# Layer 2's edge stage: VectorE takes a group's maximum before its counts, ScalarE copies layer 1's messages last in a step

## The chip, the cores and the metric

One core of one Trainium2 chip runs the whole program. The time is the device time of that core in microseconds (us); lower is better. Kernels are compared by the median of their runs.

## What is computed

A graph of N = 50000 nodes and E = 25000 edges (sorted by `dst`), 96 features a node, 32 an edge. Two edge convolutions, then one attention layer, each followed by a residual and a layer norm:

```python
def _egnn_conv(x, src, dst, edge_attr, W_msg, W_edge, W_root, b):
    msg = x[src] @ W_msg + edge_attr @ W_edge
    agg = jax.ops.segment_max(msg, dst, num_segments=x.shape[0])
    agg = jnp.where(jnp.isneginf(agg), 0.0, agg)
    return agg + x @ W_root + b
c1 = leaky_relu(_egnn_conv(X, ...layer 1...))
c2 = leaky_relu(_egnn_conv(c1, ...layer 2...))
x  = layernorm(x + c2)
x  = layernorm(x + attention(x, src, dst))   # softmax weights summed per src
```

The stage in question needs c1 only at the sources of the edges: it builds c1[src], the messages of layer 2 from it, and their maximum along runs of equal `dst`.

## The kernel before, in words

Edges are cut into 49 groups of 512 (GE), each of 4 tiles of 128. The program has four stages one after the other: layer 1's edge stage (up to 299 us), **layer 2's edge stage** (299 to 897 us, the one that changes), a stage over nodes and edges together with the attention (to about 1850 us), and the last normalization. Semaphores written out by hand order the engines; within an engine the program order holds. Tiles are two or three deep: `wait(..., g - 1)` stands for "the buffer is free".

In layer 2's edge stage step g of the loop does, by engine (names are semaphores, lines are of the kernel before):

- **POOL** (lines 507 to 522) issues four indirect gathers of group g from `m1_table` into `m1_got` (line 474, a helper), and then four indirect scatters, here called puts, of group g - 2 from `m12` into `node_table` (line 518). The puts wait for both halves of `m12`: `c_rows_made` and `c_m1_copied`. The gathers wait for `c_root_done` of group g - 2, since `m1_got` is three deep.
- **PE** (from line 1001) multiplies x[src] by the root weights (line 1007), adds the gathered maxima to the same bank (line 1010, `c_root_done`), transposes x for group g + 1 (line 1016), transposes back the maxima of group g - 1 (line 1023, `c_back_done`), computes the messages of layer 2 (line 1030, `c_msg_done`) and the second root product (line 1034, `c_root2_done`).
- **ACT** scales the root sum by the slope (line 583, `c_sloped`), copies the transposed x (line 587), copies layer 1's messages from `kept_c` into one half of `m12` (line 592, `c_m1_copied`), and the maxima of group g - 1 into the other (line 593, `c_rows_made`).
- **DVE** counts for each edge the equal sources that came earlier (line 774, four instructions, 128 to 512 wide; result `earlier`, used only after the loop), takes the larger of the root sum and its sloped copy, which finishes leaky ReLU and so c1 (line 780, `c_c1T_made`), scans the running maximum of the messages (line 785, `c_max_done`), and overwrites `kept_c` with the second root product (line 789, `c_root2_made`).
- **SP** (lines 401 to 422) loads each group's rows of `src_line`, `cut_line` and edge attributes, copies x into `node_table`, zeroes `sum_table`, and stores layer 2's maxima.

Line 789 of group g overwrites the tile of `kept_c` that line 592 reads, so it waits for `c_m1_copied` at g + 1. In ACT's program that copy of group g stands in step g + 1:

```python
for g in range(-1, G + 1):
    u, b = g % 2, g - 1
```

Of the kernel before, what the change touches and what calls it, by code (L numbers as in the profile page):

```python
# [7 lines left out]
ALU = mybir.AluOpType  # L8
# [12 lines left out]
def wait(eng, s, value):  # L21

    if value > 0:
        eng.wait_ge(s, value)


def turn(ring, g, each):

    n = len(ring)
    return ring[g % n], (g // n + 1) * each if g >= 0 else 0  # L30


def gnn_program(nc, x, x_columns, attr_columns, src_take, dst_take, src_match, dst_match, dst_next, src_line,
# [4 lines left out]
    N, D = x.shape  # L38
    DE, EP = attr_columns.shape
    TILES = EP // P  # L40
    G = TILES // TG
    GE = TG * P
# [29 lines left out]
    with ctx:  # L72
# [3 lines left out]
        def sem(name):  # L76
            return ctx.enter_context(nc.semaphore(name))

        def ring(name, n=2):
            return [sem(f"{name}_{u}") for u in range(n)]  # L80

        bank = [ctx.enter_context(nc.psum_tensor(f"bank{i}", [P, 512], F32)) for i in range(8)]
# [72 lines left out]
        c1T = carve(2, GE)  # L155
        m12 = carve(3, TG, 2 * D)
# [47 lines left out]
        def group_c(g):  # L204
            return kept_c[:, g * TG:(g + 1) * TG, :]
# [45 lines left out]
        c_m1_copied = sem("c_m1_copied")  # L251
# [4 lines left out]
        c_sloped = sem("c_sloped")  # L256
        c_c1T_made = sem("c_c1T_made")
# [6 lines left out]
        c_stored = ring("c_stored", 3)  # L264
        c_put = ring("c_put", 3)
# [69 lines left out]
        PUT = 16 * TG  # L335
        LOADS = 16

        def wait_all(eng, sems, each, n=G):

            for u, s in enumerate(sems):  # L340
                eng.wait_ge(s, each * len(range(u, n, len(sems))))
# [218 lines left out]
        def _(act):  # L560
# [3 lines left out]
            for g in range(G + 1):  # L564
                u, b = g % 2, g - 1
# [11 lines left out]
            for g in range(-1, G + 1):  # L577
                u, b = g % 2, g - 1
                if 0 <= g < G:
                    wait(act, c_root_done, g + 1)  # L580
                    wait(act, c_msg_done, g - 1)
                    wait(act, c_root2_done, g - 1)
                    nc.scalar.activation(c1T[0:D, u, :], bank[2 + 4 * u][0:D, 0:GE], ACT.Copy, scale=SLOPE).then_inc(c_sloped, 1)  # L583
                if g + 1 < G:
                    wait(act, c_xT_done, g + 2)
                    wait(act, c_root_done, g)
                    nc.scalar.copy(featT[0:D, 1 - u, :], bank[1 - u][0:D, 0:GE]).then_inc(c_xT_made, 1)
                if b >= 0:
                    wait(act, c_back_done, b + 1)
                    wait(act, *turn(c_put, b - 3, PUT))  # L590
                    wait(act, *turn(c_stored, b - 3, 16))
                    nc.scalar.copy(m12[:, b % 3, :, 0:D], group_c(b)).then_inc(c_m1_copied, 1)  # L592
                    nc.scalar.copy(m12[:, b % 3, :, D:2 * D], bank[5 + 2 * (b % 2)][:, 0:TG * D].rearrange(  # L593
                        "p (j d) -> p j d", d=D)).then_inc(c_rows_made, 1)

            wait_all(act, c_put, PUT)
            wait_all(act, c_stored, 16)
# [71 lines left out]
            for g in range(LAST + 1):  # L669
                u = g % 2  # L670
# [11 lines left out]
        def _(dve):  # L682
# [32 lines left out]
            for g in range(G + 1):  # L715
                u, b = g % 2, g - 1
# [50 lines left out]
            link(nc.vector.memset(top[0:D, 1, GE - 1:GE], 0.0))  # L767
            for g in range(G):
                u = g % 2
                wait(dve, *turn(c_row_in, g, 16))  # L770
                wait(dve, c_counted, g)
                for j in range(TG):
                    t, lo = g * TG + j, GE - (j + 1) * P
                    counted = nc.vector.scalar_tensor_tensor(
                        matched[:, j, lo:GE], src_row[:, u, 0:GE - lo], src_f[:, t:t + 1], before[:, lo:GE],
                        ALU.is_equal, ALU.mult, accum_out=earlier[:, t:t + 1])
                counted.then_inc(c_counted, 1)
                root = bank[2 + 4 * u][0:D, 0:GE]
                wait(dve, c_sloped, g + 1)
                nc.vector.tensor_tensor(c1T[0:D, u, :], root, c1T[0:D, u, :], ALU.max).then_inc(c_c1T_made, 1)  # L780
                wait(dve, *turn(c_cut_in, g, 16))
                wait(dve, c_msg_done, g + 1)
                wait(dve, c_back_done, g - 1)
                wait(dve, c_max_done, g)
                nc.vector.tensor_tensor_scan(top[0:D, u, :], cut[0:D, u, :], bank[3][0:D, 0:GE],  # L785
                                             top[0:D, 1 - u, GE - 1:GE], ALU.add, ALU.max).then_inc(c_max_done, 1)
                wait(dve, c_root2_done, g + 1)
                wait(dve, c_m1_copied, g + 1)
                nc.vector.tensor_tensor(group_c(g),  # L789
                                        bank[4][:, 0:TG * D].rearrange("p (j d) -> p j d", d=D),  # L790
                                        b2[:, None, :].to_broadcast([P, TG, D]), ALU.add).then_inc(c_root2_made, 1)
# [133 lines left out]
            for g in range(LAST + 2):  # L925
                u, b = g % 2, g - 1
# [245 lines left out]
```

## Time and profile before

| | |
|---|---|
| runs | 2035.64, 2038.02, 2039.34 us; median 2038.02 |
| profiled execution | 2040.08 us, its span 2038.3 us |
| busy share of the span | PE 70%, POOL 67%, DVE 63%, ACT 42% |
| layer 2's edge stage | first gather at 300.21 us, last put issued at 897.45 us |

The span is from the first to the last instruction; the time of the execution holds 1.78 us around it. A row of the timeline gives the start, the length, the engine, the line and what ended the idle time before it. "Issue" as the reason means that the engine waited for nothing that the profile shows. DMA instructions of POOL show how long POOL worked on the issue, not how long the data moved.

### The profile page before, as it was taken

The page shows a single profiled execution, that of the slowest core. Times are in us where ns is not written, and L with a number is a line of the kernel's source. Part 1 is how long each engine was busy: PE and PEld are TensorE (multiplying, and loading weights), DVE is VectorE, ACT ScalarE, POOL GpSimd, SP SyncE. Part 2 cuts the span into 40 slices and gives each one's busy share as a digit, 9 for nine tenths or more (in the row PEclk, how much of TensorE's full clock was granted, in tenths as well). Part 3 has the DMA queues.
Part 4 walks back from the last instruction along what each step waited for, and adds up shares of the span by engine and source line. Part 5 has one row for each costly group of instructions (what it writes and reads, how often), then busy time and mean ns, then how long its engine had stood idle before and what let it go on. Part 6 is the DMA issues. An engine that isn't in the chain of part 4 may idle for free.

```text
span 2038.3 us, 26714 instructions
## 1 busy us (share of the span) xinstructions
PE 1418.5 (70%) x7940; PEld 1074.5 (53%) x7940; DVE 1283.8 (63%) x4634; ACT 865.6 (42%) x1849; POOL 1365.6 (67%) x1215
## 2 busy tenths in 40 slices
PE   4666665666666666648988898899889889980000
PEld 3444444444444444436777777777777777760000
DVE  5777782333333333337777777777787787765997
ACT  1111111111111111115656665665565566564898
POOL 7777715666666666655777777787777777754342
PEclk8777776666666666659999999999999999995555
DMA  8999978777777777736666666666666666544675
GB/s 234 292 293 290 293 237 186 183 177 174 176 183 174 176 181 178 174 104 175 147 158 163 149 148 154 157 149 142 162 156 138 157 162 145 141 89 130 237 239 174
DMA packets 322964, 365.79 MB, mean 179 GB/s; under 512 B 159531, under 2 KB 252163, under 8 KB 322821
## 3 DMA queue, kind: packets, MB, share of 16 engines
q1 hardware_dynamic: 256965, 276.91, 44.9%
q0 software_dynamic: 65856, 87.18, 24.8%
q8 instruction: 64, 1.05, 0.2%
q14 instruction: 79, 0.65, 0.1%
HBM read 236.59 MB, written 146.56 MB: 188 GB/s over the span
## 4 chain that ended last, share of the span: by engine, by line
DVE 32%; PE 16%; issue 4%; ACT 2%; DMA 1%; POOL 1%; DVEq 0%; SPq 0%; ACTq 0%; POOLq 0%
DVE arena L805 8%; PE bank L1101 7%; DVE arena L919 3%; PE bank L1047 3%; DVE arena L833 2%; PE bank L1050 2%; PE bank L1061 2%; PE bank L1057 2%; DVE arena L879 2%; DVE arena L903 1%; DVE arena L836 1%; DVE arena L906 1%; DVE arena L828 1%; DVE kept_x L836 1%; DVE kept_c L848 1%
## 5 line engine op out<-in xcount | busy, mean ns | idle before, releaser
L474 POOL DMA_INDIRECT arena<-m_table,ptr x392 | 397.7, 1015 | 121.3 <-issue 121.3
L546 POOL DMA_INDIRECT sum_table<-arena,put_sum x196 | 310.4, 1584 | 99.5 <-issue 56.5
L518 POOL DMA_INDIRECT node_table<-arena x196 | 207.4, 1058 | 142.7 <-ACT arena L593 96.8
L474 POOL DMA_INDIRECT arena<-node_table,dst_t x196 | 188.9, 964 | 82.3 <-issue 49.1
L583 ACT ACTIVATE arena<-bank 96x512 f32<-96x512 f32 x49 | 29.1, 594 | 478.8 <-PE bank L1010 478.8
L474 POOL DMA_INDIRECT kept_x<-x,arena x196 | 188.6, 962 | 60.0 <-issue 59.4
L1030 PE MATMUL bank<-arena 128*96 128x512 f32 x98 | 98.1, 1104 | 185.6 <-DVE arena L780 185.6
L601 ACT ACTIVATE arena<-bank 96x512 f32<-96x512 f32 (+1 forms) x294 | 153.1, 538 | 145.3 <-PE bank L1050 78.0
L828 DVE TENSOR_TENSOR arena<-bank,arena 96x512 f32<-96x512 f32 x147 | 99.6, 677 | 163.3 <-ACT arena L601 163.3
L1061 PEld LDWEIGHTS bank<-w2r,arena 97*128 97x128 f32 x1176 | 151.5, 192 | 93.1 <-DVE arena L828 66.2
L1050 PEld LDWEIGHTS bank<-ident,arena 128*96 128x96 f32 x1176 | 148.8, 167 | 87.6 <-issue 84.5
L789 DVE TENSOR_TENSOR kept_c<-bank,arena 128x384 f32<-128x384 f32 x49 | 27.3, 558 | 262.1 <-ACT arena L592 262.1
L1101 PE MATMUL bank<-arena 128*128 128x100 f32 x980 | 149.2, 319 | 53.0 <-DVE arena L879 53.0
L1061 PE MATMUL bank<-w2r,arena 97*128 97x96 f32 x1176 | 156.8, 276 | 37.3 <-DVE arena L828 37.3
L1101 PEld LDWEIGHTS bank<-arena 128*128 128x128 f32 x980 | 140.2, 230 | 65.6 <-DVE arena L879 65.6
L1047 PE MATMUL bank<-arena,w1r 97*96 97x512 f32 x294 | 159.8, 625 | 0.0
L1050 PE MATMUL bank<-ident,arena 128*96 128x128 f32 x1176 | 156.5, 277 | 2.3 <-DMA arena<-node_table 2.3
L677 ACT ACTIVATE arena<-arena 128x96 f32<-128x96 f32 x400 | 145.9, 452 | 13.3 <-DVE arena L943 13.3
L554 POOL TENSOR_TENSOR arena<-arena 128x1536 f32<-128x1536 f32 x25 | 69.7, 2787 | 101.6 <-DVE arena L933 101.6
L785 DVE TENSOR_TENSOR_SCAN arena<-arena,bank 96x512 f32<-96x512 f32 x49 | 62.5, 1276 | 105.4 <-issue 104.1
L977 PE MATMUL bank<-arena 98*128 98x130 bf16 x392 | 66.4, 260 | 89.0 <-DVE arena L721 89.0
L1030 PEld LDWEIGHTS bank<-arena 128*96 128x96 f32 x98 | 19.1, 255 | 197.4 <-DVE arena L780 197.4
(137 smaller groups left out, 3402.5 us busy)
## 6 DMA issues: line engine op xcount, KB each, us to landing
arena<-node_table SPq DMA_DIRECT2D x98, 576.0 KB, 4.7
node_table<-arena SPq DMA_DIRECT2D x49, 768.0 KB
arena<-src_line SPq DMA_DIRECT2D x98, 256.0 KB, 4.0
sum_table<-arena SPq DMA_DIRECT2D x51, 400.0 KB, 6.6
arena<-sum_table SPq DMA_DIRECT2D x48, 400.0 KB, 3.8
arena<-cut_line SPq DMA_DIRECT2D x98, 192.0 KB, 4.4
arena<-x_columns SPq DMA_DIRECT2D x98, 192.0 KB, 3.8
node_table<-x SPq DMA_DIRECT2D x48, 384.0 KB, 6.1
```

The lines of the kernel that those rows point to most:

```text
L474: return pool.indirect_dma_start(out=into, out_offset=None, in_=table, in_offset=bass.IndirectOffsetOnAxis(ap=idx, axis=0)).then_inc(done, 16)
L518: pool.indirect_dma_start(out=node_table, in_=m12[:, b % 3, j, :], in_offset=None, out_offset=bass.IndirectOffsetOnAxis(ap=put_agg[:, t:t ...
L546: pool.indirect_dma_start(out=sum_table, in_=sums[:, b % 2, j, :], in_offset=None, out_offset=bass.IndirectOffsetOnAxis(ap=put_sum[:, t:t ...
L601: return nc.scalar.activation(into, of, ACT.Copy, scale=SLOPE).then_inc(done, 1)
L677: made = nc.scalar.activation(last_out[:, u, r, :], last_pre[:, u, r, :], ACT.Identity, scale=last_rstd[:, u, r:r + 1], bias=last_shift[:, ...
L805: measured = nc.vector.bn_stats(into[:, at + r, :], rows[:, r, :])
L828: nc.vector.tensor_tensor(c1, bank[k % 2][0:D, :], c1, ALU.max).then_inc(u_c1T_made, 1)
L1030: nc.tensor.matmul(bank[3][0:D, 0:GE], wcat[1][:], c1T[:, u, :], start=True, stop=True).then_inc(c_msg_done, 1)
L1047: nc.tensor.matmul(into[0:D, :], w1r[:], unit_xT[0:D + 1, k % 2, :], start=True, stop=False)
L1050: done = nc.tensor.matmul(into[0:D, r * P:(r + 1) * P], raw[k % RAW][:, r, 0:D], ident[:], start=False, stop=(r == TG - 1))
L1061: done = nc.tensor.matmul(into[:, r * D:(r + 1) * D], unit_c1T[0:D + 1, k % 2, r * P:(r + 1) * P], w2r[:], start=False, stop=(r == TG - 1))
L1101: done = nc.tensor.matmul(bank[7][:, t * DV:(t + 1) * DV], same[:, at:at + P], vals[:, a, :], start=(a == t), stop=(a == TG - 1))
```

## The change

On DVE the instruction of line 780 goes ahead of the four counts of the same group. On ACT the copy of layer 1's messages is made for group g in step g, as the step's last instruction, in place of group g - 1 in the middle of the step. No instruction is added or removed.

```diff
@@ scalar, loop of layer 2's edge stage
                 if b >= 0:
                     wait(act, c_back_done, b + 1)
-                    wait(act, *turn(c_put, b - 3, PUT))
-                    wait(act, *turn(c_stored, b - 3, 16))
-                    nc.scalar.copy(m12[:, b % 3, :, 0:D], group_c(b)).then_inc(c_m1_copied, 1)
                     nc.scalar.copy(m12[:, b % 3, :, D:2 * D], bank[5 + 2 * (b % 2)][:, 0:TG * D].rearrange(
                         "p (j d) -> p j d", d=D)).then_inc(c_rows_made, 1)
+                if 0 <= g < G:
+                    wait(act, *turn(c_put, g - 3, PUT))
+                    wait(act, *turn(c_stored, g - 3, 16))
+                    nc.scalar.copy(m12[:, g % 3, :, 0:D], group_c(g)).then_inc(c_m1_copied, 1)
@@ vector, loop of layer 2's edge stage
             for g in range(G):
                 u = g % 2
+                root = bank[2 + 4 * u][0:D, 0:GE]
+                wait(dve, c_sloped, g + 1)
+                nc.vector.tensor_tensor(c1T[0:D, u, :], root, c1T[0:D, u, :], ALU.max).then_inc(c_c1T_made, 1)
                 wait(dve, *turn(c_row_in, g, 16))
                 wait(dve, c_counted, g)
...
                 counted.then_inc(c_counted, 1)
-                root = bank[2 + 4 * u][0:D, 0:GE]
-                wait(dve, c_sloped, g + 1)
-                nc.vector.tensor_tensor(c1T[0:D, u, :], root, c1T[0:D, u, :], ALU.max).then_inc(c_c1T_made, 1)
                 wait(dve, *turn(c_cut_in, g, 16))
```

How the instructions stand, on the two engines that the change touches. DVE before, one step in the middle of layer 2's edge stage, behind the last instruction of the step ahead of it (in these rows "arena" holds nearly every tile: 128x128 to 128x512 are the four counts, the 96x512 row of `TENSOR_TENSOR` is the maximum, the 96x512 row below it is the scan):

```order
L789 TENSOR_TENSOR kept_c<-bank,arena 128x384 [waits c_m1_copied,c_root2_done]
L774 SCALAR_TENSOR_TENSOR arena<-arena,src_f 128x128 [waits c_counted,c_row_in_1]
L774 SCALAR_TENSOR_TENSOR arena<-arena,src_f 128x256
L774 SCALAR_TENSOR_TENSOR arena<-arena,src_f 128x384
L774 SCALAR_TENSOR_TENSOR arena<-arena,src_f 128x512
L780 TENSOR_TENSOR arena<-bank,arena 96x512 [waits c_sloped]
L785 SCALAR_TENSOR_TENSOR arena<-arena,bank 96x512 [waits c_back_done,c_max_done,c_msg_done,c_cut_in_1]
```

DVE now, from the maximum to the scan of one step:

```order
L773 TENSOR_TENSOR arena<-bank,arena 96x512 [waits c_sloped]
L778 SCALAR_TENSOR_TENSOR arena<-arena,src_f 128x128 [waits c_counted,c_row_in_1]
L778 SCALAR_TENSOR_TENSOR arena<-arena,src_f 128x256
L778 SCALAR_TENSOR_TENSOR arena<-arena,src_f 128x384
L778 SCALAR_TENSOR_TENSOR arena<-arena,src_f 128x512
L786 SCALAR_TENSOR_TENSOR arena<-arena,bank 96x512 [waits c_back_done,c_max_done,c_msg_done,c_cut_in_1]
```

The maximum stands ahead of the counts; the scan and the overwrite of `kept_c` keep their places behind them.

ACT before, one step and the start of the next:

```order
L583 ACTIVATE arena<-bank 96x512 [waits c_root2_done,c_msg_done,c_root_done]
L587 COPY arena<-bank 96x512 [waits c_root_done,c_xT_done]
L592 COPY arena<-kept_c 128x4x96 [waits c_stored_1,c_put_1,c_back_done]
L593 COPY arena<-bank 128x4x96
L583 ACTIVATE arena<-bank 96x512 [waits c_root2_done,c_msg_done,c_root_done]
```

ACT now:

```order
L583 ACTIVATE arena<-bank 96x512 [waits c_root2_done,c_msg_done,c_root_done]
L587 COPY arena<-bank 96x512 [waits c_root_done,c_xT_done]
L590 COPY arena<-bank 128x4x96 [waits c_back_done]
L595 COPY arena<-kept_c 128x4x96 [waits c_stored_2,c_put_2]
L583 ACTIVATE arena<-bank 96x512 [waits c_root2_done,c_msg_done,c_root_done]
```

The copy from `kept_c` (line 592, now 595) has moved behind the copy of the maxima (line 593, now 590), and it is the copy of the next group.

## Rows read from the trace of the kernel before

**Rows 1.** The page: busy time of each engine, share of the span

```profile
PE 1418.5 (70%) x7940; PEld 1074.5 (53%) x7940; DVE 1283.8 (63%) x4634; ACT 865.6 (42%) x1849; POOL 1365.6 (67%) x1215
```

**Rows 2.** Waits from 340 to 895 us: who waited, total us, times, longest

```profile
DVE kept_c L789 <- ACT arena L592: 252.3, 47, 6.2
POOL node_table L518 <- ACT arena L593: 86.7, 47, 5.9
```

**Rows 3.** Timeline of one step, PE, ACT, DVE: start, us, engine, line [idle before]

```profile
701.49 1.92 PE L1010 MATMUL bank<-ident,arena 128*96 128x128 f32 x8
703.20 1.06 PE L1016 MATMUL bank<-ident,kept_x 128*96 128x128 f32 x4
703.44 0.59 ACT L583 ACTIVATE arena<-bank 96x512 f32<-96x512 f32 x1 [9.95 <-PE bank L1010]
704.05 0.85 PE L1023 MATMUL bank<-ident,arena 96*128 96x96 f32 x4
704.93 0.51 ACT L592 COPY arena<-kept_c 128x384 f32<-128x384 f32 x1
705.35 0.47 ACT L593 COPY arena<-bank 128x384 f32<-128x384 f32 x1
705.55 0.56 DVE L789 TENSOR_TENSOR kept_c<-bank,arena 128x384 f32<-128x384 f32 x1 [5.84 <-ACT arena L592]
706.02 0.34 DVE L774 SCALAR_TENSOR_TENSOR arena<-arena,src_f 128x128 bf16<-128x128 int32 x1
706.23 1.01 POOL L518 DMA_INDIRECT node_table<-arena  x1 [2.11 <-ACT arena L593]
707.24 0.75 DVE L774 SCALAR_TENSOR_TENSOR arena<-arena,src_f 128x512 bf16<-128x512 int32 x1
707.91 0.68 DVE L780 TENSOR_TENSOR arena<-bank,arena 96x512 f32<-96x512 f32 x1
708.64 2.02 PE L1030 MATMUL bank<-arena 128*96 128x512 f32 x2 [3.75 <-DVE arena L780]
710.46 1.86 PE L1034 MATMUL bank<-w2r,arena 96*128 96x96 f32 x8
710.76 1.27 DVE L785 TENSOR_TENSOR_SCAN arena<-arena,bank 96x512 f32<-96x512 f32 x1 [2.17 <-issue]
712.11 1.92 PE L1007 MATMUL bank<-arena,w1r 97*96 97x512 f32 x2
713.82 1.68 PE L1010 MATMUL bank<-ident,arena 128*96 128x128 f32 x8
715.53 0.59 ACT L583 ACTIVATE arena<-bank 96x512 f32<-96x512 f32 x1 [9.71 <-PE bank L1010]
```

**Rows 4.** Timeline of POOL over one step: puts, then gathers, then puts

```profile
502.93 1.01 POOL L518 DMA_INDIRECT node_table<-arena  x1 [1.85 <-ACT arena L593]
504.25 1.30 POOL L518 DMA_INDIRECT node_table<-arena  x1 [0.30 <-issue]
505.85 0.97 POOL L518 DMA_INDIRECT node_table<-arena  x1 [0.30 <-issue]
...
508.40 0.98 POOL L474 DMA_INDIRECT arena<-m_table,ptr  x1 [0.30 <-issue]
...
512.20 0.94 POOL L474 DMA_INDIRECT arena<-m_table,ptr  x1 [0.30 <-issue]
515.23 1.01 POOL L518 DMA_INDIRECT node_table<-arena  x1 [2.08 <-ACT arena L593]
```

**Rows 5.** Timeline of POOL: the first put, the last gather, the last put

```profile
323.85 1.01 POOL L518 DMA_INDIRECT node_table<-arena  x1 [8.70 <-ACT arena L593]
...
870.43 0.94 POOL L474 DMA_INDIRECT arena<-m_table,ptr  x1 [0.30 <-issue]
...
896.48 0.97 POOL L518 DMA_INDIRECT node_table<-arena  x1 [0.30 <-issue]
```

**Rows 6.** Gathers of line 474, 340 to 895 us: us from issue to landing

```profile
DMA to landing us min/median/max: 3.9/5.4/7.7
```

**Rows 7.** DMA issues at the stage's start, 300 to 320 us: count, median us to landing

```profile
arena<-m_table,ptr POOLq DMA_INDIRECT x12, 8.5
```

## The prediction

> **What bounds the kernel now.** I read the page first: no engine is busy beyond 70% [rows 1], so the average names no bound and the stage must be read by itself. Only layer 2's edge stage is touched. Its waits come next: DVE sits 252 us ahead of line 789 until ACT's copy of line 592, and POOL 87 us ahead of its puts until ACT's copy of line 593 [rows 2]. The timeline of one step shows the ring that these waits form [rows 3]. ACT slopes group g (703.44). Then come its other copies; line 592 at 704.93 releases line 789 of group g - 1 on DVE (705.55), which has been idle 5.84 us. Behind line 789 the four counts run from 706.02 to 707.91, and only then comes the maximum (707.91), for which PE has been idle 3.75 us. PE then runs lines 1030, 1034, 1007 and 1010 without a gap and releases ACT at 715.53. From 703.44 to 707.91, 4.47 us, the ring is inside ACT and DVE, though the maximum needs nothing but the slope.
>
> Beside the ring stands POOL. One POOL step in [rows 4] takes 515.23 - 502.93 = 12.30 us, and 2.08 us of it is idle. 0.30 us of gap stands ahead of every POOL instruction, also where nothing is waited for, so 1.78 us are a true wait. The rest, **10.52 us**, is what POOL needs: 5.47 for four puts (508.40 - 502.93) and 5.05 for four gathers.
>
> The mean step is read from the ends [rows 5]: from the first put at 323.85 to the last gather of that step is 9.27 us (512.20 - 502.93), and the last gather of the stage, 45 steps later, starts at 870.43. (870.43 - 323.85 - 9.27) / 45 = **11.94 us**.
>
> **The change, part by part.**
>
> DVE's order. The counts' 1.89 us and the wait for line 789 leave the way between slope and maximum. At the stage's first step, and in every step if the new order holds, the maximum starts as soon as the slope is done: 0.63 us from slope start to maximum start (0.59 and a hand-over, estimated from the length of line 583). From maximum start to line 1030 is 0.73 us. So PE's own ring becomes: line 1010 start to slope 1.71, 0.63, 0.73, line 1030 1.82, line 1034 1.65, line 1007 1.71, each from start to start in [rows 3]: 8.25 us. The two transposes on PE stand in the same place; in this step they end at 704.90, 3.41 us behind line 1010's start, against 1.71 + 0.63 + 0.73 = 3.07, so where PE runs this slowly the ring is 8.6 us. The counts themselves now lie beside line 1030: 1.89 us of counts against its 2.02 us, so the scan, which needs line 1030's result, starts at about the same distance. The counts' result is read only behind the loop. I cost them at nothing; if the cover fell short by their whole length, the scan, and with it the SP loads that wait for it, would be 1.9 us later, and the scan's next reader on PE, line 1023, is a whole step away.
>
> ACT's order. Line 592 moves behind line 593 and serves the next group. Two effects. The maxima of group g - 1 are copied 0.42 us earlier (705.35 - 704.93), and the puts with them. And line 789 of group g finds its copy made in step g itself, about 2.6 us behind the slope, when line 1034, its other input, ends only about 4.8 us behind the slope. So it runs in its own step and does not sit ahead of the next maximum. Without this half, line 789 would still stand ahead of the maximum and wait for ACT's third copy. What the copy itself newly waits for: the puts and the store of group g - 3 must have landed, one group nearer than before in ACT's program. POOL issues those puts ahead of the gathers of group g, and step g on PE cannot start without these gathers, so the wait is over when ACT comes to it. Behind it on ACT stands only the next slope, over 5 us away. Cost: nothing.
>
> PE (8.25 to 8.6) and POOL (10.52) now race, and **POOL is the longer**. POOL's order is gathers g, puts g - 2, gathers g + 1, puts g - 1. Will its data be there in time? Count from the start t of the last gather of group g. It lands at t + 5.4 in the median [rows 6], line 1010 to slope takes 1.71, and from slope to puts 2.79 us pass now (706.23 - 703.44), 2.37 without line 592. The puts of group g - 1 can go at t + 9.5. POOL comes to them at t + 0.94 + 0.30 + 10.52 = t + 11.8. It does not wait in the median, and just not at the longest landing seen, 7.7 us.
>
> The sum. The first put of the stage moves 0.42 up, to 323.4. Then 9.27 and 45 steps of 10.52 bring the last gather to 806.1, against 870.43: **64.3 us**. The tail: now the last put starts 26.05 and ends 27.0 us behind the last gather's start (896.48 + 0.97 - 870.43). After the change the puts of group 47 go at 9.5 (the sum above), end 5.47 later at 15.0, and those of group 48, ready by about 13.7 (slope at 7.1, then 0.63, 0.73, 1.82 and 0.30 to the scan, 1.27, transposes 0.9, copy 0.5 and hand-over 0.4), end at 20.2: **6.8 us** less. Together 71.1 us, and the later stages wait for the last put and keep their length. 2040.08 - 71.1 = 1969.0 us against the profiled execution's own time. That execution was 2.06 us above the median of the runs, so for the median I say **1967 us**.
>
> The uncertain size is POOL's 10.52. One put, the second, takes 1.30 us where the next takes 0.97 [rows 4], and in [rows 3] the second put falls on the 512-wide count and the maximum. The counts will fall on other POOL instructions. If none is hit, a step is 10.19 us: 45 x 0.33 = 15 us more gain, 1952. If two are hit, it is 10.85, and the time 1982. I keep 10.52, the value measured with the same five DVE instructions beside POOL.
>
> Here a rule speaks against the change. The Trainium skill, page "SBUF — State Buffer", section on SBUF's two separate sides, says that a DVE operation with two SBUF inputs and a GpSimd operation that reads SBUF exclude each other for the whole instruction. By that rule each count could hold POOL for its full length. The trace does not bear it out in full: all four counts fall on puts today and lengthen one by 0.33 us.
>
> A second page decides how POOL is read. "Perfetto Trace Analysis", section "GPSIMD Engine Instruction", says to take start-to-start spacing and not the reported length. The trace agrees as far as it goes: the 0.30 us gaps never close. By lengths alone POOL would need 8.3 us a step and PE would be the bound.
>
> **The rivals.**
>
> (a) The gathers land late. A faster pace puts the same bytes into less time. If the longest landing L decides, two steps take L + 13.35 us (0 to landing, 4.08 to the puts, 9.27 to the last gather two groups on). L = 7.7 gives 10.52, L = 8.5 gives 10.93, and 45 x 0.41 = 18 us less gain: 1985. For it: 8.5 us is the median at the stage's start [rows 7]. Against: that is the start-up burst. Chance 7%.
>
> (b) The same mechanism, and **slower**: the step passes 11.94 only where L passes 10.5. L = 11.2 would give 12.28, 45 x 0.34 = 15 us more: 2053. Against it: in the steady part no gather took over 7.7, and a slower pace would itself relieve the DMA engines. Chance 3%.
>
> (c) The counts hold POOL in full, also slower: 10.19 + 1.89 = 12.08 us a step, 6 us more: 2044. Against: the 0.33 of today. Chance 2%.
>
> (d) POOL's gaps are no need of its own and close under pressure; then PE's 8.6 us decide, and 45 x 3.34 = 150 us plus the tail go: about 1881. Against: the gap is there ahead of every gather, while POOL is late. Chance 2%.
>
> (e) The change does not free the maximum: line 789, or the load of the source row ahead of the counts, holds DVE anyway, and the step stays 11.94. Chance 2%: the row loads are issued two steps ahead.
>
> **How the numbers follow.** POOL sets the pace (10.19 to 10.85 a step): 84%, time 1952 to 1982. The range takes in the two bounds and most of (a): 1950 to 1990. About 0.2% (4 us) can be told from no change. Faster: 84 + 7 + 2 = 93%. Same: (e), 2%. Slower: (b) and (c), 5%.
>
> **What would show it.** Right: POOL's puts wait for nothing beyond the 0.30 us gap; steps of 10.2 to 10.9 us; the maximum 0.6 us behind the slope; PE idle ahead of line 1010 for gathers in place of line 1030 for DVE; line 789 in its own step, waiting for line 1034. Wrong: puts that still wait for ACT in most steps (a, b), counts or POOL instructions clearly longer than today (c), or a last put that is not about 71 us earlier.

## The result and the profile after

| | before | change |
|---|---|---|
| median of 6 runs | 2037.62 us (2035.64 to 2044.45) | 1993.54 us (1989.77 to 1998.35) |
| ratio, 95% interval | | 0.9779 (0.9759 to 0.9800) |
| profiled execution | 2040.08 us, span 2038.3 us | 1998.35 us, span 1996.6 us |

The change is faster by 44 us. 71 were forecast, and 1993.5 us lies just outside the range of 1950 to 1990. The profiled execution of the change is the slowest of its six; it is 41.7 us faster than the one before.

Busy time on the page of the profile after, which answers to [rows 1]; POOL has become busier by 29 us though it executes the same instructions:

```profile
PE 1328.1 (67%) x7940; PEld 1014.8 (51%) x7940; DVE 1280.7 (64%) x4634; ACT 867.3 (43%) x1849; POOL 1394.7 (70%) x1215
```

Waits of the change from 340 to 850 us (who waited for whom: total us, times, longest), which answer to [rows 2]; lines 773, 778, 786, 790, 590 and 595 of the changed kernel are 780, 774, 785, 789, 593 and 592 of the one before, and PE's lines 1008 to 1035 are one lower there:

```profile
DVE arena L773 <- ACT arena L583: 315.6, 46, 13.0
...
PE bank L1011 <- DMA arena<-m_table,ptr: 221.5, 40, 10.9
...
PE bank L1031 <- DVE arena L773: 8.3, 15, 0.8
...
POOL node_table L518 <- ACT arena L590: 2.8, 4, 1.4
...
DVE kept_c L790 <- PE bank L1035: 0.3, 1, 0.3
```

PE's wait for the maximum before, from 340 to 895 us:

```profile
PE bank L1030 <- DVE arena L780: 177.2, 46, 4.1
```

The ring of waits is gone as forecast. DVE no longer waits ahead of the overwrite of `kept_c` (252 us before), PE hardly waits for the maximum (8 us in place of 177), but for gathers, and POOL's puts wait for ACT 2.8 us in all, which includes the usual gaps (87 us before). POOL sets the pace. (TensorE's mean granted clock from 340 to 850 us rose too, from 0.64 to 0.75, but PE waits for gathers now; `dve_only` below, with 0.66 to 0.67 there, has the shorter step.) Only POOL's own need is wrong, and the timeline of one step shows how. POOL and DVE, with the ACT and PE instructions around them (start, us, engine, line):

```profile
600.84 0.59 ACT L583 ACTIVATE arena<-bank 96x512 f32<-96x512 f32 x1 [9.26 <-PE bank L1011]
601.20 0.96 POOL L474 DMA_INDIRECT arena<-m_table,ptr  x1 [0.30 <-issue]
601.47 0.69 DVE L773 TENSOR_TENSOR arena<-bank,arena 96x512 f32<-96x512 f32 x1 [7.43 <-ACT arena L583]
602.08 0.34 DVE L778 SCALAR_TENSOR_TENSOR arena<-arena,src_f 128x128 bf16<-128x128 int32 x1
602.21 2.02 PE L1031 MATMUL bank<-arena 128*96 128x512 f32 x2
602.34 0.48 DVE L778 SCALAR_TENSOR_TENSOR arena<-arena,src_f 128x256 bf16<-128x256 int32 x1
602.47 2.38 POOL L474 DMA_INDIRECT arena<-m_table,ptr  x1 [0.30 <-issue]
602.75 0.61 DVE L778 SCALAR_TENSOR_TENSOR arena<-arena,src_f 128x384 bf16<-128x384 int32 x1
603.29 0.74 DVE L778 SCALAR_TENSOR_TENSOR arena<-arena,src_f 128x512 bf16<-128x512 int32 x1
604.33 1.28 DVE L786 TENSOR_TENSOR_SCAN arena<-arena,bank 96x512 f32<-96x512 f32 x1 [0.28 <-issue]
605.15 0.94 POOL L474 DMA_INDIRECT arena<-m_table,ptr  x1 [0.30 <-issue]
```

The maximum starts 0.63 us behind the slope, and PE follows 0.74 later, as in the sum. But the gather that starts at 602.47, inside the run of counts, takes 2.38 us in place of 0.94. It ends at 604.85, 0.82 us behind the end of the last count (603.29 + 0.74 = 604.03). A step later the same law:

```profile
613.43 0.34 DVE L778 SCALAR_TENSOR_TENSOR arena<-arena,src_f 128x128 bf16<-128x128 int32 x1
...
614.10 2.11 POOL L474 DMA_INDIRECT arena<-m_table,ptr  x1 [0.30 <-issue]
...
614.65 0.74 DVE L778 SCALAR_TENSOR_TENSOR arena<-arena,src_f 128x512 bf16<-128x512 int32 x1
```

614.10 + 2.11 = 616.21, and the last count ends at 615.39: 0.82 again. Laying every DMA instruction of the stage against its run of counts gives rows like these (start behind the run's start, length, end behind the run's end):

```
+0.18   0.98   -0.79      starts from +0.1 to about +0.35 us are let through
+0.39   2.38   +0.82
+0.68   2.10   +0.83
+1.01   1.82   +0.88
+1.47   1.30   +0.81
```

An instruction that starts between about +0.36 us and the run's end is **held until the run is over** and then needs its remaining 0.8 to 0.9 us. Six that start close to the run's start, from 0.14 us ahead of it to 0.10 behind, are lengthened a little, to 1.06 to 1.34 us, and end 0.8 us behind the first, 128-wide count. The kernel before obeys this too. Its second put starts at 707.54, when the run has 0.45 us left (its counts start at 706.02 and the last, at 707.24, takes 0.75 us [rows 3]), and so it loses the 0.33 us that the prediction took for the price of the whole run:

```profile
707.54 1.30 POOL L518 DMA_INDIRECT node_table<-arena  x1 [0.31 <-issue]
```

The first put and the counts were both released by ACT's copies, 0.2 us apart, in nearly every step; so one put was let through and the other came late, in 43 of 45 steps. Now the counts follow PE's pace and the puts and gathers follow POOL's, and the two drift past each other.

The ends of the stage, POOL only, which answer to [rows 5]:

```profile
325.37 1.82 POOL L518 DMA_INDIRECT node_table<-arena  x1 [10.62 <-ACT arena L590]
...
336.59 0.94 POOL L474 DMA_INDIRECT arena<-m_table,ptr  x1 [0.30 <-issue]
...
839.05 0.95 POOL L474 DMA_INDIRECT arena<-m_table,ptr  x1 [0.30 <-issue]
...
855.62 0.97 POOL L518 DMA_INDIRECT node_table<-arena  x1 [0.30 <-issue]
```

(839.05 - 336.59) / 45 = 11.17 us a step, against 11.94 before and 10.52 forecast. In these 45 steps 52 of 360 DMA instructions are longer than 1.05 us and together 40.0 us too long; real idle time is 1.5 us. With the 10.2 us a step that POOL takes in the kernels without counts below, 10.2 + 40.0/45 + 1.5/45 = 11.1.

### The profile page after: what moved, and what is told of

It is laid out like the page before. It is cut to its first block, busy times and chain, and to the rows that moved or that the text cites. A ratio compares the mean times of both kernels' runs of the same rounds, so it can differ in the third digit from the quotient of the medians.

```text
span 1996.6 us, 26714 instructions
## 1 busy us (share of the span) xinstructions
PE 1328.1 (67%) x7940; PEld 1014.8 (51%) x7940; DVE 1280.7 (64%) x4634; ACT 867.3 (43%) x1849; POOL 1394.7 (70%) x1215
## 3 DMA queue, kind: packets, MB, share of 16 engines
q8 instruction: 64, 1.05, 0.2%
## 4 chain that ended last, share of the span: by engine, by line
DVE 32%; PE 17%; issue 4%; ACT 2%; DMA 1%; POOL 1%; DVEq 0%; SPq 0%; ACTq 0%; POOLq 0%
DVE arena L806 8%; PE bank L1102 8%; DVE arena L920 3%; PE bank L1048 3%; DVE arena L834 3%; PE bank L1051 2%; PE bank L1062 2%; PE bank L1058 2%; DVE arena L880 2%; DVE arena L904 2%; DVE arena L837 1%; DVE arena L907 1%; DVE arena L829 1%; DVE kept_x L837 1%; DVE kept_c L849 1%
## 5 line engine op out<-in xcount | busy, mean ns | idle before, releaser
L474 POOL DMA_INDIRECT arena<-m_table,ptr x392 | 432.0, 1102 | 121.3 <-issue 117.3
L518 POOL DMA_INDIRECT node_table<-arena x196 | 201.6, 1029 | 71.6 <-issue 57.3
L773 DVE TENSOR_TENSOR arena<-bank,arena 96x512 f32<-96x512 f32 x49 | 33.6, 687 | 334.2 <-ACT arena L583 334.2
L1011 PE MATMUL bank<-ident,arena 128*96 128x128 f32 x392 | 85.3, 388 | 229.0 <-DMA arena<-m_table,ptr 228.8
L1011 PEld LDWEIGHTS bank<-ident,arena 128*96 128x96 f32 x392 | 70.8, 242 | 270.6 <-DMA arena<-m_table,ptr 268.5
L829 DVE TENSOR_TENSOR arena<-bank,arena 96x512 f32<-96x512 f32 x147 | 99.6, 677 | 165.8 <-ACT arena L602 165.8
L1051 PEld LDWEIGHTS bank<-ident,arena 128*96 128x96 f32 x1176 | 149.9, 168 | 87.7 <-issue 84.1
L1051 PE MATMUL bank<-ident,arena 128*96 128x128 f32 x1176 | 157.3, 278 | 2.8 <-DMA arena<-node_table 2.8
L978 PE MATMUL bank<-arena 98*128 98x130 bf16 x392 | 61.9, 249 | 91.0 <-DVE arena L722 91.0
L1058 PE MATMUL bank<-arena,ident 128*128 128x384 f32 x294 | 119.8, 489 | 0.0
```

Source lines behind the costliest of these rows:

```text
L474: return pool.indirect_dma_start(out=into, out_offset=None, in_=table, in_offset=bass.IndirectOffsetOnAxis(ap=idx, axis=0)).then_inc(done, 16)
L518: pool.indirect_dma_start(out=node_table, in_=m12[:, b % 3, j, :], in_offset=None, out_offset=bass.IndirectOffsetOnAxis(ap=put_agg[:, t:t ...
L1011: done = nc.tensor.matmul(into[0:D, j * P:(j + 1) * P], m1_got[:, g % 3, j, :], ident[:], start=False, stop=(j == TG - 1))
L1051: done = nc.tensor.matmul(into[0:D, r * P:(r + 1) * P], raw[k % RAW][:, r, 0:D], ident[:], start=False, stop=(r == TG - 1))
L1058: nc.tensor.matmul(into[:, 0:TG * D].rearrange("p (r d) -> p r d", d=D), ident[:], raw[k % RAW][:, :, D:2 * D], start=True, stop=False)
```

## The experiments

Theory A, formed after the result: the run of counts on VectorE holds GpSimd's DMA instructions. Theory B, its rival: GpSimd is slowed by traffic, since the same bytes move in less time. Each kernel was timed beside the kernel before on the same chip, but the three rounds of kernels ran on three chips; across rounds the ratios are the thing to compare. Steps, holds and idle time in the tables below are read from the 45 steps between the same points as above: held us is the time by which instructions exceed 1.0 us, idle us the time beyond POOL's usual gap.

### Counts left out, and counts spread

`no_counts`: the loop over j on DVE is replaced, so this kernel leaves out the counts.

```diff
-                for j in range(TG):
...
-                counted.then_inc(c_counted, 1)
+                nc.vector.memset(earlier[:, g * TG:(g + 1) * TG], 1.0).then_inc(c_counted, 1)
```

> The change with the four counts of a group left out (one small memset of the counts' results to 1 in their place, so every attention sum goes to a spare row). Theory A, the hold: GpSimd's DMA instructions are held by the run of counts on VectorE, one in nearly every step; without counts none of them is longer than 1.05 us, a step of the stage takes 10.2 us in place of 11.17, and the time is 45 x 0.98 = 44 us below the change: about 1950 us. Theory B, traffic: GpSimd is slowed because the same bytes move in less time; then instructions of 2 us stay and the time is about 1990 us or more.

`spread`:

```diff
-                for j in range(TG):
+                for j in (0, 1):
...
                                              top[0:D, 1 - u, GE - 1:GE], ALU.add, ALU.max).then_inc(c_max_done, 1)
+                for j in (2,):
...
                                         b2[:, None, :].to_broadcast([P, TG, D]), ALU.add).then_inc(c_root2_made, 1)
+                for j in (3,):
...
+                counted.then_inc(c_counted, 1)
```

> The change with the same four counts, but spread: the first two behind the maximum, the third behind the scan, the fourth behind the overwrite of kept_c. Theory A: a DMA instruction of GpSimd is held to the end of the run of counts that goes on when it starts, so it now loses 0.3 us at most in place of up to 1.45; steps of 10.25 to 10.4 us, time 1953 to 1962 us. Theory B (traffic) or a hold that does not depend on the length of the run: as the change, about 1993 us.

| kernel | median us | ratio, interval | step | held us | idle us |
|---|---|---|---|---|---|
| change | 1993.5 | 0.978 (0.976 to 0.980) | 11.17 | 40.0 | 1.5 |
| no_counts | 1965.5 | 0.966 (0.962 to 0.970) | 10.57 | 0.0 | 16.6 |
| spread | 1966.8 | 0.967 (0.963 to 0.971) | 10.60 | 12.5 | 3.2 |

Theory B falls: without counts no DMA instruction is above 1.05 us, at a faster pace. Theory A's mechanism holds, but its time was 15 us too low: with the holds gone, idle time came, 16.6 us ahead of puts. That is a second term, taken up below. With the same four counts in three places the holds fall from 40.0 to 12.5 us, and this complete kernel is 27 us faster than the change, though 5 us slower than its range. The law covers only part of what is left: 23 of its 57 lengthened instructions end 0.8 to 0.9 us behind a count. Most of the others' time is in instructions that start in the first 0.3 us of the scan, take 1.2 to 1.4 us and end 1.5 us behind the scan's start; what lengthens them is not known.

### Each half alone

`act_only` keeps the order of DVE and moves only the copy on ACT; `dve_only` moves only the maximum (the diff is the half of the change's).

> Only ScalarE's half: layer 1's messages are copied last in a step, VectorE keeps counts ahead of the maximum. Theory A: line 789 no longer waits for ScalarE, so the counts of the next group run right behind it, some 4 us ahead of the slope, and the maximum is not late; GpSimd sets the pace and is held as in the change: 1985 to 2000 us. Rival: the maximum must be ahead of the counts to win anything; then 1.9 us a step come back, which makes the step about 11.9 us and the time 2030 us.

> Only VectorE's half: the maximum goes ahead of the counts, the copy of layer 1's messages stays where it was. Line 789 still stands ahead of the next maximum and waits for ScalarE's copy; the ring of waits is 8.25 us plus 1.95 us for that, 10.2 us, about GpSimd's own need. Theory A: the second put starts inside the counts and is held by about 1 us, a step takes about 11.2 us, time 1993 to 2005 us. Rival: this half alone is worth only its 1.9 us of counts as far as the ring goes, without any hold: 10.5 us a step, 1972 us.

| kernel | median us | ratio, interval | step | held us | idle us |
|---|---|---|---|---|---|
| act_only | 1984.8 | 0.977 (0.973 to 0.982) | 10.92 | 31.0 | 0.4 |
| dve_only | 1984.9 | 0.975 (0.971 to 0.980) | 10.98 | 33.3 | 0.0 |

Either half alone is worth what both are; `act_only` comes out at the lower end of theory A's range, and the range for `dve_only` was 8 us too high. The prediction's remark that without ACT's half the overwrite of `kept_c` would still stand ahead of the maximum is true (DVE waits 297 us for line 592 in `dve_only`, from 340 to 830 us), but costs nothing: POOL is never idle there. That ring, by the estimate above 10.2 us, is below the 10.98 us that POOL then needs. With ACT's half alone the counts run early, while DVE would be idle anyway. The rivals of both expectations (1972 and 2030 us) are off.

### What holds GpSimd, and for how long

`one_input` replaces each count by a comparison with one SBUF input:

```diff
-                    counted = nc.vector.scalar_tensor_tensor(
-                        matched[:, j, lo:GE], src_row[:, u, 0:GE - lo], src_f[:, t:t + 1], before[:, lo:GE],
-                        ALU.is_equal, ALU.mult, accum_out=earlier[:, t:t + 1])
+                    counted = nc.vector.tensor_scalar(
+                        matched[:, j, lo:GE], src_row[:, u, 0:GE - lo], src_f[:, t:t + 1], None,
+                        ALU.is_equal)
```

> The change with each count replaced by a comparison of the same width that reads one SBUF tile, not two (the mask and the sum are left out, the results set to 1, so every attention sum goes to a spare row). Theory A1: only VectorE operations with two SBUF inputs hold GpSimd; then no DMA instruction of the stage is above 1.05 us and the time is that of no counts at all, 1960 to 1970 us. Theory A2: any run of VectorE operations between SBUF tiles holds it; then instructions of 1.3 to 2.2 us stay and the time is 1985 us or more.

`breaks` puts a small operation between the counts:

```diff
+                    if j < TG - 1:
+                        nc.vector.tensor_scalar(between[:, j, :], src_row[:, u, 0:P], 1.0, None, ALU.is_equal)
```

> The change with a comparison of 128 columns that reads one SBUF tile put between each two counts, three of some 0.2 us a step, all 4 counts still in one place. Theory A3: the hold lasts as long as two-input operations follow one another, and a one-input one between them lets GpSimd in; then an instruction loses at most what one count is long, none is above about 1.5 us, and the time is 1965 to 1975 us. Theory A4: GpSimd is held until VectorE's whole run is over, whatever it is made of; the run is 2.6 us, instructions reach 3 us, and the time is about 45 x 0.6 = 27 us above the change, 2015 to 2025 us.

`twice` has a second copy of the four counts ahead of the first, into tiles `matched_too` and `earlier_too`:

```diff
+                    nc.vector.scalar_tensor_tensor(
+                        matched_too[:, j, lo:GE], src_row[:, u, 0:GE - lo], src_f[:, t:t + 1], before[:, lo:GE],
+                        ALU.is_equal, ALU.mult, accum_out=earlier_too[:, j:j + 1])
```

> The change with each group counted twice (the second time into tiles of its own), a run of 3.9 us in place of 1.95. If GpSimd is held until the run is over, the instruction that is caught loses 1.95 us more in each step: 13.1 us a step, 45 x 1.95 = 88 us above the change, about 2080 us, with instructions up to 4.4 us. If the hold has a fixed price each time, as the 0.33 us of the kernel before suggested, the time stays within 20 us of the change.

| kernel | median us | ratio, interval | step | held us | idle us |
|---|---|---|---|---|---|
| one_input | 1971.0 | 0.967 (0.961 to 0.973) | 10.71 | 8.2 | 14.2 |
| breaks | 2009.7 | 0.987 (0.981 to 0.992) | 11.44 | 53.2 | 0.0 |
| twice | 2019.5 | 0.992 (0.989 to 0.994) | 11.68 | 54.6 | 9.9 |

`one_input`: the long holds are gone, short ones stay. In this stretch the put starts inside the run of comparisons, which ends at 612.87 (four of them on one row), and loses 0.28 us only:

```profile
611.61 1.26 DVE L779 TENSOR_SCALAR arena<-arena,src_f 128x128 bf16<-128x128 int32 x4
...
612.50 1.25 POOL L518 DMA_INDIRECT node_table<-arena  x1 [0.93 <-ACT arena L590]
```

In all, 38 instructions lose 8.2 us, 0.2 us each, and the longest gather takes 1.53 us. So A1 is wrong as it stands, though its time is nearly right: one-input comparisons hold GpSimd too. The put above ends 0.88 us behind the run's end, as a put behind the counts does. But GpSimd gets in between the comparisons. This gather starts 0.58 us into a run and ends 0.46 us behind its end, where a run of counts keeps a gather until 0.82 behind:

```profile
574.80 1.26 DVE L779 TENSOR_SCALAR arena<-arena,src_f 128x128 bf16<-128x128 int32 x4
575.38 1.14 POOL L474 DMA_INDIRECT arena<-m_table,ptr  x1 [0.30 <-issue]
```

What makes the difference isn't isolated. The comparisons lack the second SBUF input, but also the sum (`accum_out`), and they are shorter: 0.48 us in place of 0.74 at 512 columns, 1.26 in place of 1.95 in all. A one-input operation with the sum, or as long as a count, was not tried.

`breaks`: the one-input operation between the counts does not let GpSimd in. The gather that starts at 598.21 waits over two of them, until the last count ends at 599.61, and needs 0.83 us more:

```profile
598.05 0.22 DVE L783 TENSOR_SCALAR arena<-arena 128x128 bf16<-128x128 int32 x1
598.19 0.61 DVE L779 SCALAR_TENSOR_TENSOR arena<-arena,src_f 128x384 bf16<-128x384 int32 x1
598.21 2.23 POOL L475 DMA_INDIRECT arena<-m_table,ptr  x1 [0.30 <-issue]
...
598.73 0.22 DVE L783 TENSOR_SCALAR arena<-arena 128x128 bf16<-128x128 int32 x1
598.87 0.74 DVE L779 SCALAR_TENSOR_TENSOR arena<-arena,src_f 128x512 bf16<-128x512 int32 x1
```

A4 is right as to the kind and 5 to 15 us too high in the time. The hold seems to work the other way round as well. Just ahead of those rows, a comparison that starts 0.64 us into a gather takes 0.44 us, not 0.22, and ends just behind the gather:

```profile
596.87 1.03 POOL L475 DMA_INDIRECT arena<-m_table,ptr  x1 [0.30 <-issue]
597.51 0.44 DVE L783 TENSOR_SCALAR arena<-arena 128x128 bf16<-128x128 int32 x1
```

`twice` lies between its two expectations, and the timeline tells why. The run of eight is not one hold:

```profile
604.34 0.74 DVE L780 SCALAR_TENSOR_TENSOR arena<-arena,src_f 128x512 bf16<-128x512 int32 x1
604.59 1.37 POOL L520 DMA_INDIRECT node_table<-arena  x1 [0.31 <-issue]
...
605.01 0.34 DVE L785 SCALAR_TENSOR_TENSOR arena<-arena,src_f 128x128 bf16<-128x128 int32 x1
...
606.23 0.74 DVE L785 SCALAR_TENSOR_TENSOR arena<-arena,src_f 128x512 bf16<-128x512 int32 x1
606.26 1.57 POOL L520 DMA_INDIRECT node_table<-arena  x1 [0.30 <-issue]
```

The first put ends at 605.96, 0.88 us behind the end of the first 512-wide count (605.08), though more counts follow at once. In the change, `twice` and `breaks`, where 190 of 194 lengthened instructions end 0.8 to 0.9 us behind a count, an instruction caught in the 256, 384 or 512-wide count is released at the end of the 512-wide one, where that is part of the run, and one caught in the 128-wide count at the end of that one. Why GpSimd gets in ahead of or behind the 128-wide count, and not between the others, stays open. What the time is made of does not depend on it.

### The second term: late gathers

> The kernel without counts, and also without the 256 KB a step of source rows that only the counts need (16 x 16 elements are loaded in their place). Theory L: what kept the kernel without counts at 10.57 us a step and not at 10.20 is that gathers land late in some steps, since the DMA engines are busier; with a sixth of the bytes gone GpSimd's puts wait in fewer steps, a step takes 10.2 to 10.4 us, and the time is 1948 to 1958 us. Rival: the waits come from elsewhere on the way from gather to put; then 1965 us as without counts.

The diff against `no_counts` is the load of `src_row` in the SP loop, cut to 16 x 16 elements. It gave 1972.0 us, ratio 0.969 (0.963 to 0.974), a step of 10.63 us and 19.6 us of idle time. Bytes and the DMA engines' share are down (0.75 of the time busy between 340 and 800 us, 0.81 in `no_counts`), the waits are not: theory L falls. The timeline of `no_counts` shows the wait; SP's bulk transfers, ACT, PE and POOL:

```profile
678.45 0.59 ACT L583 ACTIVATE arena<-bank 96x512 f32<-96x512 f32 x1 [13.16 <-PE bank L1005]
...
682.87 0.56 SPq L413 DMA_DIRECT2D node_table<-x  x1
...
683.47 0.83 SPq L415 DMA_DIRECT2D sum_table<-arena  x1
...
684.07 0.59 ACT L583 ACTIVATE arena<-bank 96x512 f32<-96x512 f32 x1 [3.25 <-PE bank L1005]
...
688.30 0.56 SPq L413 DMA_DIRECT2D node_table<-x  x1
...
688.89 0.92 SPq L415 DMA_DIRECT2D sum_table<-arena  x1
689.87 0.95 POOL L474 DMA_INDIRECT arena<-m_table,ptr  x1 [0.31 <-issue]
...
699.71 2.02 PE L1005 MATMUL bank<-ident,arena 128*96 128x128 f32 x8 [11.44 <-DMA arena<-m_table,ptr]
...
704.01 1.00 POOL L518 DMA_INDIRECT node_table<-arena  x1 [3.00 <-ACT arena L590]
```

Slopes stand at 678.45, 684.07 and then 701.77: PE runs two groups close together and then waits. SP, which waits for DVE's scans, and so follows PE, puts two steps' bulk transfers (784 KB each) 5.4 us apart. The gather issued at 689.87, behind both, is used only at 699.71, and the puts of the pair's second group wait 3.0 us. Distances from slope to slope (line 583), us:

```
before      11.8 12.1 11.8 12.1 11.8 12.1 11.8 12.1 ...
change      12.0  7.4 14.2 11.3 11.3 11.7  8.5 14.2  6.3 17.2 ...
no_counts    5.1 14.5  5.9 16.1  6.3 13.4  6.4 14.9  6.3 14.6 ...
```

So theory P, bunching: not how many bytes move, but when. It was tried with one line for SP, ahead of the bulk transfers of step g:

```diff
+                    wait(sp, *turn(c_got, g, PUT))
                     rows = slice(g * BLOCK, min((g + 1) * BLOCK, N))
                     sp.dma_start(node_table[rows, 2 * D:NODE], x[rows, :]).then_inc(x_copied, 16)
```

> The kernel without counts; in addition SP waits for the gathers of group g to land before it issues the bulk transfers of step g (x into node_table, zeros into sum_table). Theory P, bunching: TensorE now runs groups in pairs, 5 to 6 and 14 to 17 us apart, SP issues two steps' bulk transfers close together, the gathers behind them land up to 10 us late, and that is what keeps the pairs going and lets GpSimd's puts wait. With the bulk transfers tied to the gathers the steps come evenly, about 10.2 us apart, the puts wait less than 5 us in all (16.6 us without the wait), and the time is 1950 to 1957 us. Rival: lateness does not depend on how the transfers are bunched; pairs or waits stay and the time is 1965 us.

> The kernel with spread counts and the same wait of SP ahead of the bulk transfers. Theory P: even steps; what is left is the short holds, 12.5 us in all, so 10.3 to 10.5 us a step, 1955 to 1963 us. Rival: as spread counts alone, 1967 us.

> The kernel before with the counts left out. Its ring of waits loses the counts' 1.89 us of 11.94 and so comes to 10.1 us, and GpSimd needs 10.2: the two are about equal. If the counts on VectorE are all that the kernel before lost, the time is 2037 - 45 x 1.6 = 1965 us, or up to 10 us less where the ring keeps the steps even; if TensorE's order or ScalarE's copy cost more than I think, it stays above 1985 us.

> The change itself once more, beside the others on one chip: 1990 to 1998 us, as before; pairs of groups close together and held DMA instructions of GpSimd are seen again.

| kernel | median us | ratio, interval | step | held us | idle us |
|---|---|---|---|---|---|
| no_counts_paced | 1945.9 | 0.958 (0.954 to 0.962) | 10.22 | 0.0 | 0.8 |
| spread_paced | 1960.5 | 0.964 (0.960 to 0.968) | 10.66 | 18.4 | 0.0 |
| before_no_counts | 1953.5 | 0.961 (0.957 to 0.965) | 10.21 | 0.0 | 0.4 |
| change_again | 1990.6 | 0.980 (0.976 to 0.984) | 11.09 | 37.1 | 0.0 |

Theory P is borne out: when the bulk transfers move counts, not how many bytes. With SP tied to the gathers the slopes are 7.3 to 12.1 us apart and no longer come in pairs, the idle time falls from 16.6 to 0.8 us, and a step takes 10.22 us. Whether two bursts close together are needed, or one burst ahead of a gather is enough to make it late, this run can't separate. The gathers' times from issue to landing, first `no_counts` (340 to 830 us), then `no_counts_paced` (340 to 800 us):

```profile
DMA to landing us min/median/max: 2.9/4.4/9.8
```

```profile
DMA to landing us min/median/max: 2.3/3.5/5.5
```

The time was 4 us better than the range given: the start of the stage gained too (its first put is at 318.8 us, not 322.5). That the bulk transfers no longer crowd the first gathers is the likely reason, not a tested one: PE starts on group 0's gathers at 305.5 us here and at 310.9 in `no_counts`. But first puts differ as much between executions of one kernel, 325.4 and 319.9 us for the change.

`before_no_counts`, the kernel before with the same memset in place of its counts, says what the counts were to it. Its ring, less 1.9 us, comes to 10.1 us, POOL never waits, and it takes 1953.5 us without any reordering. The ring still ties DVE and PE to ACT's copies there, and the slopes come more evenly, 7.1 to 13.8 us apart against 5.1 to 17.7 in `no_counts`; that this is the reason is my reading, not tested by itself. `spread_paced` is the fastest complete kernel by its median: 1960.5 us, 30 us below the change on the same chip. Over `spread` it is not clearly ahead: the intervals of the two ratios overlap. Its time is inside the range given, its steps are not: the idle time goes from 3.2 us to nothing, but the holds rise from 12.5 to 18.4 us, and a step takes 10.66 us, above the 10.5 expected. What the profiled executions differ by is at the start (first put at 316.1 us, not 324.3), where executions of one kernel differ too. `change_again` repeats the change: 1990.6 us, a step of 11.09 us, 37.1 us of holds, and the same law.

## Why the prediction was right or wrong

- **The ring and its end: right.** The maximum came 0.63 us behind the slope, PE's wait for it and DVE's for line 592 are gone, the overwrite of `kept_c` runs in its own step, ACT's copy waits for nothing.
- **"POOL is the longer": right.** Puts hardly wait for anything, PE waits for gathers. That start-to-start spacing, not length, is what POOL needs is shown by the kernels without counts: 10.21 and 10.22 us a step, gaps included. Rival (d) is out. (The eight lengths of the step in [rows 4] add up to 8.07 us, not to the 8.3 of the prediction; nothing hangs on it.)
- **POOL's need, 10.52 us: the step that failed.** The prediction read 0.33 us as what the counts cost POOL and took 10.85 as the upper bound. That figure belonged to one relative position, which the old ring fixed and the change undid. Measured 11.17 (11.09 in `change_again`): 45 x 0.65 = 29 us less gain. This was rival (c), priced at 12.08 for a hold of the full 1.89 us and given 2%. Its mechanism is the one at work, at 0.9 us a step. The Trainium skill's rule ("SBUF — State Buffer", the section on its two separate sides: whichever comes first has the shared ports for the whole instruction) was set aside for that 0.33. The trace of before could have shown the law: its put ends 0.85 us behind the last count, so its 0.33 us are what was left of the run, not the price of the run. The runs bear the rule out in that the counts, which have two SBUF inputs, hold GpSimd, and they show a hold that outlasts the single instruction.
- **The start: 3.9 us missed.** The first put came at 325.37, not 323.4. PE came to group 1's sum at half speed: its granted clock from 316 to 322 us is 0.50 (1.2 GHz), where the kernel before has 1.00 (2.4 GHz). The messages of group 0, before and after:

```profile
316.02 1.10 PE L1030 MATMUL bank<-arena 128*96 128x512 f32 x2 [0.55 <-DVE arena L780]
```

```profile
316.00 2.02 PE L1031 MATMUL bank<-arena 128*96 128x512 f32 x2 [0.62 <-DVE arena L773]
```

And from the first put to the group's last gather 11.22 us passed, not 9.27: two of its puts were held, those at 325.37 and 330.05. The clock's part differs between executions: in `change_again` it is 1.00 from 316 to 322 us, the first put comes at 319.91, and the last one ends 50.5 us earlier than before.
- **The tail: 2.7 us more.** From the last gather's start to the last put's end 17.5 us passed (855.62 + 0.97 - 839.05), 20.2 forecast: PE had run ahead and the puts of group 47 followed at once. The sum: 71.1 - 29.1 - 3.9 + 2.7 = 40.8 us, and the last put ends 40.9 us earlier (856.59 against 897.45). That the start and the tail nearly cancel is chance.
- **Late gathers (a): 1.5 us of idle time in this kernel**, but more of them follow as soon as the holds go. The cause I gave, the same bytes in less time, was wrong (`no_counts_light`); it is when the bulk transfers go (`no_counts_paced`).
- **Slower (b), and no effect (e):** did not occur.

## What to carry to other kernels

A cost read from a schedule in which two engines are locked to each other holds for that phase only; when a change frees one of them, price the collision by its law (here: held until the run is over) and average it over the phases. VectorE work with two SBUF inputs beside a GpSimd that issues DMAs back to back is worth cutting into separate short pieces, as `spread` shows. And when a tight ring of waits is removed, look at what it had kept even: transfers issued on one engine's progress may now come in bursts ahead of those that the next step waits for.

## What was not expected of the hardware

- A DMA instruction of GpSimd (0.94 to 1.01 us) that starts over 0.35 us into a run of two-input VectorE operations grows to as much as 2.4 us in the change (2.7 in `breaks`) and ends 0.81 to 0.88 us behind the run. One-input operations in between do not release it (2.23 us in the row of `breaks`); a run of one-input operations holds it for one or two of them, 0.2 us on average (1.25 us in the row of `one_input`, 1.53 at most). The 512-wide counts kept their 0.74 us; one-input comparisons that met a DMA instruction took up to 0.46 us in place of 0.22 (`breaks`).
- The 128-wide count is an exception in both directions (`twice`), and in `spread` over half of the lengthened instructions do not follow the law; both are unexplained.
- Median landing times say little: in `no_counts` gathers landed after 4.4 us in the median, less than the 5.4 of before [rows 6], and yet the late ones, up to 9.8 us, held back 12 of 45 groups of puts.
